# Graph layer over an 8192 x 8192 matrix: three landing slots of three cells, half-cell transposes, a fourth slot in the re-read

### Which function is being tuned?

```python
h = jnp.maximum(_layernorm(x, axis=-1), 0.0)        # x: 8192 x 128, fp32
A_hat = adj + jnp.eye(8192)                         # adj: 8192 x 8192, fp32, used as dense
d_inv_sqrt = jnp.sum(A_hat, axis=1) ** (-0.5)
A_norm = d_inv_sqrt[:, None] * A_hat * d_inv_sqrt[None, :]
out = x + jax.nn.relu(A_norm @ (h @ W.T))           # W: 128 x 128
```

### What does the change do?

The two slots of four cells become three slots of three cells. `SLOTS` = 3 governs SyncE's loads; ScalarE issues `AHEAD` = 2 pieces ahead, so the slot that its issue needs is that of piece m - 1 when it has summed piece m. In the re-read, the three `third` buffers together are a fourth slot of three cells. A transposed cell is made and used in two halves: `adjT` has three buffers of half a cell. Small tiles move into parts of `acc` that are not in use at the time, and the stores of the results are placed by position in the re-read. A far stripe of 13 cells, which doesn't fit the narrower slots, is split into 12 and 1, with one VectorE addition for its sums.

```diff
-    MOST = 4
-    SLOTS = 2
-    TURNS = 2
+    MOST = 3
+    SLOTS = 3
+    AHEAD = 2
+    HALVES = 2
+    TURNS = 3
-    JUNKS = 4
+    JUNKS = 3
...
+        widths = [] if cells <= 0 else [cells] if cells <= MOST * B else [MOST * B, cells - MOST * B]
+        for k, width in enumerate(widths):
+            per = min(B, MOST * B // width)
...
+    slot_of = [m % SLOTS for m in range(AGAIN)]
+    slot_of += [((AGAIN + k % (SLOTS + 1)) % SLOTS if k % (SLOTS + 1) < SLOTS else SLOTS) for k in range(len(landing) - AGAIN)]
...
-        third = [sb(f"third{i}", [P, C, CELL]) for i in range(3)]
-        adjT = [sb(f"adjT{i}", [P, R, G]) for i in range(TURNS)]
+        thirds = sb("thirds", [P, 3 * C * CELL])
+        third = [thirds[:, i * C * CELL:(i + 1) * C * CELL].rearrange("p (c j) -> p c j", c=C) for i in range(3)]
+        slot.append(thirds)
+        adjT = [sb(f"adjT{i}", [P, R // HALVES, G]) for i in range(TURNS)]
...
         def load_piece(queue, quarters, m):
-            if m >= SLOTS:
-                kind, u, v, n, _ = landing[m - SLOTS]
...
+            before = before_in_slot[m]
+            if before is None:
+                if slot_of[m] == SLOTS:
+                    queue.wait_ge(t_done, transposed(column_at[NB - 1] + BAND))
+            elif landing[before][0] == "again":
+                kind, u, v, n = landing[before][:4]
+                queue.wait_ge(t_done, transposed(place[u, v + n - 1]))
+            else:
+                queue.wait_ge(act_freed, by_act[before])
+                if landing[before][0] == "left":
+                    queue.wait_ge(dve_freed, by_dve[before])
...
             def next_piece(m):
-                load_piece(act, (2, 3), m + SLOTS)
+                load_piece(act, (2, 3), m + AHEAD)
...
             def product(n):
-                pe.wait_ge(t_done, n + 1)
...
-                for r in range(R):
-                    ins = nc.tensor.matmul(bank[g % BANKS][:], support[:, v * R + r, :], adjT[n % TURNS][:, r, :], ...)
-                ins.then_inc(used, 1)
+                for k in range(HALVES):
+                    at = HALVES * n + k
+                    pe.wait_ge(t_done, at + 1)
+                    for r in range(R // HALVES):
+                        t = k * R // HALVES + r
+                        ins = nc.tensor.matmul(bank[g % BANKS][:], support[:, v * R + t, :], adjT[at % TURNS][:, r, :], ...)
+                    ins.then_inc(used, 1)
...
             def transposes(n):
-                nc.vector.transpose(adjT[n % TURNS][:].rearrange("p t (c i) -> p t c i", i=Q),
-                                    cells.rearrange("p c (t r) -> p t c r", r=Q)).then_inc(t_done, 1)
+                for k in range(HALVES):
+                    at = HALVES * n + k
+                    if at >= TURNS:
+                        dve.wait_ge(used, at - TURNS + 1)
+                    half = cells[:, :, k * CELL // HALVES:(k + 1) * CELL // HALVES]
+                    nc.vector.transpose(adjT[at % TURNS][:].rearrange("p t (c i) -> p t c i", i=Q),
+                                        half.rearrange("p c (t r) -> p t c r", r=Q)).then_inc(t_done, 1)
```

More of the change, by code:

```diff
@@ L62, in split @@
         return [(first + n * i // k, n * (i + 1) // k - n * i // k) for i in range(k)] if n > 0 else []
-    def split(first, end):
-        n = end - first
-        k = -(-n // MOST)
-        return [(first + n * i // k, n * (i + 1) // k - n * i // k) for i in range(k)] if n > 0 else []
     landing = []
@@ L85, in gnn_kernel @@
         far[u] = []
[L86 to L89, removed]
+        widths = [] if cells <= 0 else [cells] if cells <= MOST * B else [MOST * B, cells - MOST * B]
+        for k, width in enumerate(widths):
+            per = min(B, MOST * B // width)
+            for bb in range(0, B, per):
+                far[u].append(len(landing))
+                landing.append(("far", u, bb, min(per, B - bb), NB - cells + k * MOST * B, width))
         left[u] = []
@@ L92, in gnn_kernel @@
             left[u].append(len(landing))
-            landing.append(("left", u, v, n, 0))
+            landing.append(("left", u, v, n, 0, 0))
+    AGAIN = len(landing)
     for u in range(NB):
@@ L97, in gnn_kernel @@
             again[u].append(len(landing))
[L98 to L103, removed]
+            landing.append(("again", u, v, n, 0, 0))
+    slot_of = [m % SLOTS for m in range(AGAIN)]
+    slot_of += [((AGAIN + k % (SLOTS + 1)) % SLOTS if k % (SLOTS + 1) < SLOTS else SLOTS) for k in range(len(landing) - AGAIN)]
+    before_in_slot, landed = [], []
+    for m in range(len(landing)):
+        earlier = [k for k in range(m) if slot_of[k] == slot_of[m]]
+        before_in_slot.append(earlier[-1] if earlier else None)
+        landed.append(16 * sum(2 * landing[k][3] if landing[k][0] == "far" else B for k in earlier + [m]))
     by_act = [sum(landing[k][0] != "again" for k in range(m + 1)) for m in range(len(landing))]
@@ L164, in gnn_kernel @@
         spread = sb("spread", [P, B, Q // R, R])
-        ones_at = sb("ones_at", [P, P])
         few = sb("few", [P, Q])
@@ L169, in gnn_kernel @@
         own_mask = sb("own_mask", [P, R, B])
-        w_sb = sb("w_sb", [D, D])
-        wT = sb("wT", [D, D])
         support = sb("support", [P, NT, D])
@@ L175, in gnn_kernel @@
         near = [sb(f"near{i}", [P, C, 2 * CELL]) for i in range(2)]
-        third = [sb(f"third{i}", [P, C, CELL]) for i in range(3)]
-        adjT = [sb(f"adjT{i}", [P, R, G]) for i in range(TURNS)]
-        junk = [sb(f"junk{i}", [P, G], mybir.dt.bfloat16) for i in range(JUNKS)]
+        thirds = sb("thirds", [P, 3 * C * CELL])
+        third = [thirds[:, i * C * CELL:(i + 1) * C * CELL].rearrange("p (c j) -> p c j", c=C) for i in range(3)]
+        slot.append(thirds)
+        adjT = [sb(f"adjT{i}", [P, R // HALVES, G]) for i in range(TURNS)]
+        junk = [sb(f"junk{i}", [P, MOST * CELL], mybir.dt.bfloat16) for i in range(JUNKS)]
         PIECES = max(len(left[u]) for u in range(NB)) + 2
@@ L182, in gnn_kernel @@
         own_quarter = sb("own_quarter", [P, B])
-        far_sum = [sb(f"far_sum{i}", [P, B]) for i in range(2)]
+        far_sum = [sb(f"far_sum{i}", [P, 2 * B]) for i in range(2)]
         by_block = sb("by_block", [P, R, C])
@@ L189, in gnn_kernel @@
         dinv = sb("dinv", [P, NT])
[L190 to L195, removed]
+        stats = acc[:, 4, :NT * 6].rearrange("p (t s) -> p t s", s=6)
+        mean, gap, var, rstd, shift = (acc[:, 5, i * NT:(i + 1) * NT] for i in range(5))
+        w_sb, wT, ones_at = (acc[:, 6, i * P:(i + 1) * P] for i in range(3))
         h = [acc[:, i, :].rearrange("p (r d) -> p r d", d=D) for i in range(2)]
@@ L211, in gnn_kernel @@
         ld_x = [sem(f"ld_x{i}") for i in range(XC)]
-        ld_slot = [sem(f"ld_slot{i}") for i in range(SLOTS)]
+        ld_slot = [sem(f"ld_slot{i}") for i in range(SLOTS + 1)]
         ld_near = [sem(f"ld_near{i}") for i in range(2)]
@@ L218, in gnn_kernel @@
         act_sums, dve_sums, junk_done = sem("act_sums"), sem("dve_sums"), sem("junk_done")
+        both_far = sem("both_far")
         added_ok, few_copied = sem("added_ok"), sem("few_copied")
@@ L232, in piece @@
             n = landing[m][3]
-            return slot[m % SLOTS][:, :C * n * CELL].rearrange("p (c j) -> p c j", c=C)
+            return slot[slot_of[m]][:, :C * n * CELL].rearrange("p (c j) -> p c j", c=C)
         def far_block(m):
-            kind, u, bb, n, cells = landing[m]
-            return slot[m % SLOTS][:, :n * B * cells * CELL].rearrange("p (a k) -> p a k", a=n)
+            kind, u, bb, n, v, cells = landing[m]
+            return slot[slot_of[m]][:, :n * B * cells * CELL].rearrange("p (a k) -> p a k", a=n)
         def kept(u, v):
@@ L249, in load_cells @@
         def load_cells(queue, quarters, m):
-            kind, u, v, n, _ = landing[m]
+            kind, u, v, n = landing[m][:4]
             for b in quarters:
                 queue.dma_start(piece(m)[b * Q:(b + 1) * Q, :, :],
-                                adj_v[u, b, :, :, v * CELL:(v + n) * CELL]).then_inc(ld_slot[m % SLOTS], 16)
+                                adj_v[u, b, :, :, v * CELL:(v + n) * CELL]).then_inc(ld_slot[slot_of[m]], 16)
         def load_far(queue, quarters, m):
-            kind, u, bb, n, cells = landing[m]
+            kind, u, bb, n, v, cells = landing[m]
             to = far_block(m).rearrange("p a (b j) -> p a b j", b=B)
@@ L260, in load_far, with transposed @@
                 queue.dma_start(to[:, a, b0:b0 + 2, :],
-                                adj_far[u, :, bb + a, b0:b0 + 2, (NB - cells) * CELL:]).then_inc(ld_slot[m % SLOTS], 16)
+                                adj_far[u, :, bb + a, b0:b0 + 2, v * CELL:(v + cells) * CELL]
+                                ).then_inc(ld_slot[slot_of[m]], 16)
+        def transposed(n):
+            return HALVES * (n + 1)
         def load_piece(queue, quarters, m):
-            if m >= SLOTS:
-                kind, u, v, n, _ = landing[m - SLOTS]
```

(75 more changed lines are left out.)

### Where does the old version spend its time?

The page is one execution under the profiler, slowest core; times in us unless marked ns, Lnnn a source line. Parts: engine busy times, 40 slices in busy tenths (PEclk is TensorE's granted clock), DMA queues, the critical chain, the costliest instruction groups (busy, mean ns, idle before and its releaser), DMA issues.

```text
span 1436.0 us, 8302 instructions
## 1 busy us (share of the span) xinstructions
PE 1020.2 (71%) x2363; PEld 458.5 (32%) x2363; DVE 810.7 (56%) x692; ACT 511.0 (36%) x1390; POOL 52.6 (4%) x61
## 2 busy tenths in 40 slices
PE   1441354566867758759598889798899799889673
PEld 1430122222323323324243334333344234334231
DVE  5342235265656557667578677676666356556342
ACT  2685566456447354262524162524000000000001
POOL 4000000000000000000000000000000100000001
PEclk9765586787988889889899989999999899999886
DMA  9869999999998989899677796969799999898952
GB/s 308 278 250 340 322 343 324 333 310 345 341 310 264 354 222 283 262 248 297 206 248 190 221 277 179 284 184 256 212 265 272 252 272 260 266 269 219 262 118 59
DMA packets 253885, 377.07 MB, mean 263 GB/s; under 512 B 10000, under 2 KB 178064, under 8 KB 253840
## 3 DMA queue, kind: packets, MB, share of 16 engines
q1 hardware_dynamic: 136208, 192.50, 46.5%
q10 hardware_dynamic: 117632, 184.04, 41.9%
HBM read 372.31 MB, written 4.19 MB: 262 GB/s over the span
## 4 chain that ended last, share of the span: by engine, by line
DMA 36%; PE 28%; DVE 13%; ACT 11%; ACTq 4%; SPq 3%; issue 3%; POOL 0%; POOLq 0%; DVEq 0%
DMA slot<-in_adj_dram 36%; PE bank L441 27%; DVE adjT L631 9%; ACT slot L485 8%; DVE part L619 3%; ACT junk L496 3%; ACTq L289 2%; ACTq L252 1%; SPq L300 1%; SPq L307 1%; ACT acc L471 1%; SPq L315 1%; DMA out_dram<-near 1%; SPq L252 0%; ACTq L260 0%
## 5 line engine op out<-in xcount | busy, mean ns | idle before, releaser
L441 PE MATMUL bank<-adjT,support 128*128 128x512 f32 x2048 | 974.6, 636 | 309.6 <-DVE adjT L631 309.4
L631 DVE STREAM_TRANSPOSE adjT<-slot 128x2048 f32<-128x2048 f32 x211 | 483.6, 2303 | 410.4 <-DMA slot<-in_adj_dram 276.5
L441 PEld LDWEIGHTS bank<-adjT,support 128*128 128x128 f32 x2048 | 411.2, 205 | 851.6 <-issue 489.4
L496 ACT ACTIVATE junk<-slot 128x384 bf16<-128x384 f32 (+3 forms) x396 | 214.9, 544 | 307.2 <-issue 195.6
L485 ACT ACTIVATE slot<-slot 128x6656 f32<-128x6656 f32 (+12 forms) x52 | 165.4, 3183 | 90.7 <-issue 51.0
L514 ACT ACTIVATE near<-near,dinv 128x128 f32<-128x128 f32 x64 | 20.5, 390 | 408.3 <-DVE near L714 408.3
L496 ACT ACTIVATE junk<-near 128x256 bf16<-128x256 f32 (+1 forms) x176 | 69.3, 394 | 79.2 <-issue 72.4
L631 DVE STREAM_TRANSPOSE adjT<-near 128x2048 f32<-128x2048 f32 x31 | 71.2, 2300 | 38.7 <-PE bank L441 38.7
L619 DVE TENSOR_REDUCE part<-slot 128x5 f32<-128x1920 f32 (+3 forms) x36 | 84.0, 2334 | 0.0
L496 ACT ACTIVATION_READ_ACCUMULATOR junk<-slot 128x1 f32 x396 | 74.0, 187 | 0.0
L376 POOL TENSOR_TENSOR dinv<-total,power 128x4 f32<-128x4 f32 x16 | 16.1, 1008 | 895.8 <-DVE total L675 895.8
(11 more groups left out here) (53 smaller groups left out, 182.7 us busy)
## 6 DMA issues: line engine op xcount, KB each, us to landing
slot<-in_adj_dram SPq DMA_DIRECT2D x58, 1024.0 KB, 12.6
slot<-in_adj_dram ACTq DMA_DIRECT2D x58, 1024.0 KB, 15.6
slot<-in_adj_dram SPq DMA_DIRECT2D x66, 768.0 KB, 11.2
slot<-in_adj_dram ACTq DMA_DIRECT2D x66, 768.0 KB, 12.0
near<-in_adj_dram SPq DMA_DIRECT2D x30, 512.0 KB, 15.5
near<-in_adj_dram ACTq DMA_DIRECT2D x30, 512.0 KB, 16.7
third<-in_adj_dram SPq DMA_DIRECT2D x28, 256.0 KB, 15.6
third<-in_adj_dram ACTq DMA_DIRECT2D x28, 256.0 KB, 14.9
```

The source lines that it names most:

```text
L441: ins = nc.tensor.matmul(bank[g % BANKS][:], support[:, v * R + r, :], adjT[n % TURNS][:, r, :], start=(n == first_of[g] and r == 0), stop ...
L496: nc.scalar.activation(junk[at % JUNKS][:, :n], cells[:, c, :], ACT.Copy, accum_out=part[u % 2][:, k, c:c + 1]).then_inc(junk_done, 1)
L631: nc.vector.transpose(adjT[n % TURNS][:].rearrange("p t (c i) -> p t c i", i=Q), cells.rearrange("p c (t r) -> p t c r", r=Q)).then_inc(t_ ...
```

### How fast was the old version?

| what | us |
|---|---|
| time, median of 3 runs (1440.1 to 1442.88) | 1440.7 |
| the profiled execution's own time | 1437.75 |
| its span in the trace | 1436.0 |
| TensorE busy | 1020.2 (71%) |
| VectorE busy | 810.7 (56%) |
| ScalarE busy | 511.0 (36%) |
| data moved by DMA | 377.07 MB, 263 GB/s mean |
| chain that ended last: DMA / TensorE / VectorE / ScalarE | 36% / 28% / 13% / 11% |
| mean granted TensorE clock | 0.863 |

### What was expected?

From about 400 us the loop through a slot was taken to bound the kernel, with neither TensorE nor the DMA engines full. 1440.7 - 60 = 1380 us, other terms cancelling; between 1335 and 1422 with 8 chances in 10.

### What happened to the run time?

The edit saved 8.3% of the run time.

The changed kernel takes 1324.2 us (median of 4 runs, 1313.91 to 1342.37) against 1440.4 us before: a ratio of 0.9168, 95% interval 0.9112 to 0.9224. That is 8.3% or about 116 us less. The profiled execution took 1313.91 us, with a span of 1312.3 us.

A forecast was written before the change was run, and what follows sets the result against it.

The forecast's parts named there:

- the loop through a slot: From about 400 us on: transpose a piece, issue the slot's next load; with two slots, loads stand still or run alone.
- I expect half of it, 60 us.: Between 400 and 1400 us: filling the DMA engines gives at most 12%, 120 us; half of that was expected.
- The other terms: Halved transposes gain perhaps 10 us, extra VectorE and ScalarE work costs about as much; the first 400 us hardly change.
- Smaller pieces: Their shorter rows were one reason to expect 60 of the 120 us; they got no size of their own.
- the rival that the prediction feared: DMA engines as good as full, 1.5 KB rows 5% slower than 2 KB: 1455 us; slower by over 0.2%: 0.09.
- Halves: TensorE gets its first half some 1.1 us earlier after a wait, perhaps 10 us; extra work costs about as much.
- The fourth slot: In the re-read, it lets the next load queue behind the running one; part of the 60 us, without its own size.

### Why the prediction missed its size

The prediction said "faster", by 60 us, to 1380 us, within 1335 to 1422. The kernel became faster by 116 us, to 1324 us, below the range.

**The main cause, and it was named rightly.** The prediction held that the loop through a slot sets the pace: with two slots, the loads stand still or run alone while a slot is used up, and a third slot lets the next load queue behind the running one. That is so. With two slots of three cells and all else as changed but the fourth slot, the kernel took 1467.7 us, more than before the change; with three slots of three cells it took 1284.4 us. One more slot is worth 183 us and carries the whole gain; all other parts of the change together take back more than they bring. In the kernel with two slots the DMA share fell to 0.70 between 600 and 700 us, at 195 GB/s; in the changed kernel it was 1.10 there, at 259 GB/s. The number of slots wasn't changed at an equal total size, so what the number does and what the memory does isn't separated: six cells of slots became nine. But from two slots of four to three of three, eight cells to nine, it is still 130 us (1414.7 to 1284.4 us).

**The step that failed: "I expect half of it, 60 us."** The prediction worked out that filling the DMA engines was worth at most 120 us (12% of 1000 us), and then took half, because ScalarE's half of each piece is issued only two pieces ahead and smaller pieces have shorter rows. The other terms were to add up to nothing, so this one stands against the 116 us that were measured, nearly double; and without the fourth slot the gain was 157 us (1441.6 to 1284.4 us), more than the 120 us that were to be the most. So two things were wrong in it. A share of 1 was taken as full, while the kernel before had stood at 1.04 between 300 and 400 us:

```profile
300.00:400.00 100.00, 72.42 (x144) 31.18 (x144) 56.95 (x45) 58.75 (x151) 1.46 (x3) 0.81 1.04 326
```

In the changed kernel the share went from 0.91, 0.79 and 0.94 to 1.06, 0.99 and 0.92 in the three windows that the prediction had looked at (500 to 600, 800 to 900 and 1200 to 1300 us). And halving was a discount for reasons that no row had a size for. That the outcome lies so near the 120 us is chance: the bound was too low, and the fourth slot gave back what lay above it. Whether issuing a third piece ahead from ScalarE would bring more wasn't tried.

**Smaller pieces.** The prediction gave them no price of their own. Alone they are dear: with two slots and halves, pieces of three cells instead of four took 1467.7 us instead of 1414.7, 53 us more. The two kernels leave the DMA engines idle alike (share 0.86 with three cells and 0.87 with four, as means from 400 to 1000 us), but the smaller pieces move 238 GB/s and the larger 254. So the rival that the prediction feared, in which shorter rows move 5% slower and the kernel ends at 1455 us, was right about the rate, 6% lower here; whether the length of the rows or the number of pieces does it isn't separated. It was wrong in taking the DMA engines as good as full. The third slot filled them, and outweighed this price: the changed kernel moves 273 GB/s as the mean of the six windows of 100 us from 400 to 1000 us, at a share of 1.04, where the kernel before moved 250 at 0.86.

**Halves.** The prediction gave them some 10 us, taken back by VectorE's work. With two slots of four cells they brought 27 us (1414.7 against 1441.6 us). As an estimate, that lies within the 40 us that 36 waits for a load, each ending in a transpose 1.1 us shorter, would give at most. In the changed kernel they bring nothing that can be measured: with whole cells at the same addresses modulo 256 bytes it took 1315.9 us against 1324.2 and 1332.2 us with halves, and 1259.7 against 1253.0 us at the other place. Why not stays open: VectorE still waits for a load 37 times in the changed kernel (190.9 us for the slots and 33.0 us for the fourth slot), against 36 times (276.5 us) before.

**The fourth slot.** The prediction counted it among the gains. Without it the kernel took 1284.4 us, 40 us less than the changed kernel by the medians. In the traces the first pass is alike (its end at 915.0 and 911.9 us) and the rest is shorter without it (371.2 against 400.4 us). SyncE issues its loads in order, and the fourth slot's first load waits for the band's last column; in the changed kernel the queue had nothing to issue from 924 to 945 us, the DMA share fell to 0.74 and 0.71, and TensorE ran short later. That this wait is the cause is read from the traces and wasn't tried alone, and by the bytes that came in until 960 us, 2.1 MB fewer, the pause itself explains some 7 of the 29 us (an estimate, at 300 GB/s).

**What neither side of the prediction had: the address.** The slots of the kernels before and after lie alike modulo 256 bytes, so no difference of address has a part in the 116 us. But it held the changed kernel back: with three small tiles allocated behind the slots, so that all large tiles start 128 bytes lower, the same program took 1253.0 us instead of 1324.2 and 1332.2 us. The packets of its two load queues took 1265 us of the 16 engines' time instead of 1346 us for the same bytes, while the engines' own instructions took the same time (half a transpose 1234 and 1232 ns). The Trainium skill, in "DMA: Bandwidth & Descriptors", section "How a descriptor splits into AXI transactions", says that a transaction must start at a multiple of 256 bytes, so that the first one of a descriptor which doesn't start there begins at the multiple below and spends time on bytes that aren't used. It says so of what a transaction reads, and the large tiles here are written by the DMA. The times agree in direction: by the order and sizes of the allocations, the slots start at a multiple of 256 bytes in the two kernels of 1253.0 and 1259.7 us and 128 bytes past one in all others. As an estimate from that page, a row of 1536 bytes is then moved in seven transactions instead of six. That this is what happens inside the chip isn't shown by these runs. They show that the loads get shorter, and that it goes with the place of the large tiles modulo 256 bytes and not with whole cells: with whole cells, a second shift by 128 bytes took the kernel from 1259.7 us back to 1315.9 us.

### What carries over to other kernels?

When loads go round a ring of buffers and the DMA share is under 1 while a consumer waits, try more and smaller slots in about the same memory before anything else (here three of three cells for two of four: 130 us of 1414.7 us). Don't take what is missing to a share of 1 as the most that can be gained, and don't take half of it without a row that gives the discount a size. Look at where the large landing buffers start: moving 128 bytes of small tiles was worth 4 to 6% here, more than the halves, the fourth slot or the piece size did. And take care that a new buffer's first load doesn't stand in an in-order queue before loads that could already go.

### What did the runs show of the hardware?

- Shifting all large tiles by 128 bytes of a partition took the kernel from 1332.2 to 1253.0 us and, with whole cells, from 1259.7 to 1315.9 us. The time that the packets of the two load queues took, summed and divided by 16 engines, went from 1346 to 1265 us and from 1230 to 1350 us, for 377.1 MB each. With the mean DMA share between 80 and 200 us at 1.05, GB/s went from 356 to 363 in the first pair of profiles; the second pair has 401 (share 1.05) and 355 (share 1.03).
- One core drew 401 GB/s for 120 us (80 to 200 us, whole cells, slots 128 bytes lower). The Trainium skill, in "DMA: Bandwidth & Descriptors", section "Where 436 GB/s comes from", gives about 358 GB/s as a core's half of what two cores share, and says that this side limits loads from HBM. This kernel ran on one core, and its 401 GB/s lie above that half.
- The DMA share of the profile reaches 1.10 with two queues filled (1000 to 1120 us of the changed kernel), so 1.0 isn't its ceiling; in windows of 20 us with shares from 1.08 to 1.11 the rate lay at 215 to 323 GB/s, so the share alone doesn't tell the rate.
- Half a transpose (128x1024) took 1231 ns and a whole one (128x2048) 2303 ns: 159 ns more for two halves than for one whole.
- The changed kernel scatters more than the kernel before: 1300.4 to 1361.5 us against 1434.8 to 1442.2 us in the same set of runs. Without the fourth slot it was 1278.4 to 1287.9 us, so filled queues alone don't make the scatter.
